# An experts stage on eight cores: last two down products in other banks, last remainder in four pieces, statistics between the last row sums

## The chip, the cores and the metric

One Trainium2 chip, all eight cores. Each core computes one quarter of the tokens of one of two batches (for the stages that need earlier tokens it computes those too); the cores do not talk to each other. The time is microseconds on the device, of the slowest core, and a run's result is the median of its executions.

Engine names as the profile has them: PE is TensorE (PEld its weight loads), DVE is VectorE, ACT is ScalarE, POOL is GpSimd, SP is SyncE, which issues the DMAs.

## The reference

Four layers follow one another, each with a residual and a row normalisation behind it: a state-space mixer, a ternary feed-forward, a linear attention with memories, and a mixture of experts. The change touches the last one alone:

```python
logits = xt @ Wr.T + bias
probs = softmax(logits)
topk_val, topk_idx = top_k(probs, 2)
w = topk_val / (sum(topk_val) + 1e-9)
g = einsum('th,ehi->tei', xt, Wg)          # 16 experts, h = 256, i = 128
u = einsum('th,ehi->tei', xt, Wu)
y = einsum('tei,eih->teh', silu(g) * u, Wd)
routed = sum of w * y over the two chosen
shared = silu(xt @ sWg) * (xt @ sWu) @ sWd
x = layernorm(x + routed + shared)
```

## The kernel before

`experts_phase` handles a core's 512 tokens as one group of four chunks of 128. All 17 experts (16 routed ones and the shared one, `E1` = 17) are computed for all tokens; the weight of an expert that a token did not choose is zero. So there are no gathers: expert `e` is a fixed sequence.

- PE: `ps_g[:, s]` and `ps_u[:, s]` (128 hidden x 512 tokens, one bank each, `s` alternates from expert to expert) from the gate and up weights. Every fp32 product is three matmuls with high and low parts (`product3`, L71 to L76), so 12 matmuls of 512 columns for an expert.
- ACT: `sil` = SiLU of `ps_g` (L2019), later `h_hi`, the rounded copy of `h` (L2029).
- DVE: `h` = `ps_u` x `sil` (L2140).
- POOL: `h_lo` = `h` - `h_hi`, one operation over 512 columns (L2052).
- PE again: the down product, four chunks of 128 tokens x 256 outputs, three matmuls each, 12 of 256 columns, all into the one tile `ps_out` (four chunks of 256 fp32 columns, two banks).
- DVE again: the row sums, `row[c] = ps_out[c] * weight[c, e] + row[c]`, four operations (L2157).

The order on each engine is written out by hand, as a software pipeline over two loop indices: `body(i, k)` runs for the group before, the current one and the next one at once, and inside it goes over `e`. In step `e` PE does gate and up of expert `e` and then the down product of expert `e - 2`; DVE likewise does `h` of `e` and the sums of `e - 2`; ACT makes `h_hi` of `e - 1`. `n` counts the steps through, so the last two down products (experts 15 and 16) fall into steps 0 and 1 of the call after the last group, where no gate and up work is left. In step 2 of that call DVE takes the row statistics (`bn_stats`, L2122), then aggregates them (L2127), computes the inverse deviation in ten small dependent operations (L2106, L97, L102 to L104), and writes the normalised rows (L2134); SP stores them in two halves (L1944).

Engines are joined by semaphores that count up. Ahead of a down product PE waits for `h_lo_ready` (POOL's remainder is there) and for `sum_ready` (DVE has read the product before it out of `ps_out`). Ahead of the sums DVE waits for `down_done`. `h_hi` and `h_lo` have two buffers, so ACT and POOL wait for `down_done` of the expert two before. Below, "product 15" is the down product of expert 15 (the last routed one), "sums 15" its row sums; expert 16 is the shared one.

Of the kernel before, what the change touches and what calls it, by code (L numbers as in the profile page):

```python
# [9 lines left out]
F32 = mybir.dt.float32  # L10
# [1878 lines left out]
def experts_phase(nc, ins, u_own, experts, out, stored):  # L1889


    with ExitStack() as ctx:
# [18 lines left out]
        ps_g, ps_u = b.ps("ps_g", [P, 2, 512]), b.ps("ps_u", [P, 2, 512])  # L1911
        ps_turn, ps_out = b.ps("ps_turn", [P, KD, 512]), b.ps("ps_out", [P, 4, D])
        ps_logits = ps_turn[:, 0, 0:4 * E]
        (ident_in, const_in, wr_ready, zeroed, xn_ready, turned, x_hi_ready, x_lo_ready, logits_done, logits_read, logits_turned, route_step,
         exp_ready, g_done, u_done, sil_ready, h_ready, h_hi_ready, h_lo_ready, down_done,
         sum_ready, bn_done, stat_done, dev_step, row_ready) = (b.sem(n) for n in (
# [33 lines left out]
        def _(pe):  # L1950
            def body(i, k):
# [3 lines left out]
                for e in range(E1):  # L1955
# [22 lines left out]
                        m.then_inc(logits_turned, 1)  # L1978
                    if (cur if e >= 2 else prev):
                        ee = (e - 2) % E1  # L1980
                        pe.wait_ge(h_lo_ready, n - 1)
                        wait(pe, sum_ready, 4 * (n - 2))
                        for c in range(4):
                            toks = slice(c * P, (c + 1) * P)
                            m = product3(nc, ps_out[:, c], h_hi[:, s, toks], h_lo[:, s, toks], d_hi[:, ee], d_lo[:, ee], True, True)
                        m.then_inc(down_done, 1)
                    if nxt:
                        if e in (3, 5):
                            d = (e - 3) // 2
# [49 lines left out]
        @block.gpsimd  # L2039
        def _(pool):  # L2040
            pool.wait_ge(wr_ready, 1)
            nc.gpsimd.tensor_tensor(wr_lo[:], wr_raw[:], wr_hi[:].bitcast(F32), ALU.subtract).then_inc(wr_ready, 1)

            def body(i, k):
                cur = exists(i, k)[1]
                for e in range(E1):
                    n = E1 * (2 * i + k) + e
                    s = (k + e) % 2
                    if cur:
                        pool.wait_ge(h_hi_ready, n + 1)  # L2050
                        wait(pool, down_done, n - 1)
                        nc.gpsimd.tensor_tensor(h_lo[:, s], h[:, s], h_hi[:, s].bitcast(F32), ALU.subtract).then_inc(h_lo_ready, 1)  # L2052

            run(pool, body)

        @block.vector
        def _(v):
# [7 lines left out]
            def route(g, slot, part):  # L2065
# [30 lines left out]
                if part == 4:  # L2096
# [2 lines left out]
                    wait(v, sum_ready, 4 * E1 * (g - 1))  # L2099
                    link(nc.vector.tensor_tensor(weight[:, slot, :, 0:E], first[:], over(chosen, E), ALU.mult))  # L2100

            def deviation(g, part):

                link = Chain(v, dev_step, DEV * g + max(0, 3 * part - 1))
# [6 lines left out]
            def body(i, k):  # L2111
# [3 lines left out]
                for e in range(E1):  # L2115
                    n = E1 * g + e
                    s = (k + e) % 2
                    if prev:
                        if e == 2:
                            v.wait_ge(sum_ready, 4 * E1 * g)  # L2120
                            for c in range(4):
                                nc.vector.bn_stats(bn[:, c], row[:, ns, c]).then_inc(bn_done, 1)  # L2122
                            v.wait_ge(bn_done, 4 * g)

                            nc.vector.tensor_copy(bn_copy[:], bn[:, 3, 0:1])
                            for c in range(4):
                                nc.vector.bn_aggr(stats[:, c], bn[:, c]).then_inc(stat_done, 1)  # L2127
# [20 lines left out]
                                route(g, k, part)  # L2148
                    if (cur if e >= 2 else prev):
                        ee, slot = (e - 2) % E1, k if e >= 2 else ns  # L2150
                        v.wait_ge(down_done, n - 1)
                        wait(v, sum_ready, 4 * (n - 2))
                        if ee == 0:
                            v.wait_ge(route_step, ROUTE)
                        for c in range(4):
                            before = xn[:, slot, c] if ee == 0 else row[:, slot, c]
                            nc.vector.scalar_tensor_tensor(row[:, slot, c], ps_out[:, c], weight[:, slot, c, ee:ee + 1], before,  # L2157
                                                           ALU.mult, ALU.add).then_inc(sum_ready, 1)
                    if nxt:
                        if e == 2:  # L2160
                            for c in range(4):
# [151 lines left out]
```

## Time and profile before

| | |
|---|---|
| time, median of 3 runs | 772.87 us (770.99 to 773.34) |
| the profiled execution's own time | 772.61 us |
| its span, slowest core (core 7) | 770.8 us |
| spans of cores 0 to 7 | 762.7, 762.5, 766.8, 763.3, 756.4, 768.2, 758.5, 770.8 us |
| busy on core 7: PE, DVE, ACT, POOL | 81%, 74%, 47%, 45% |
| experts stage on core 7 | from 669 us to the end |

How to read the rows below. A span runs from a core's first instruction to its last; the time of an execution is a little longer than the slowest span. In the order-of-time view a row is a start, a duration, the engine, the line, the operation with the tiles it writes and reads, their shapes, and how many like it follow each other; a bracket tells how long the engine had been idle and what it waited for. Operations of one engine overlap a little, so the step from start to start is shorter than the duration. The end of a matmul is modelled. In the view by stretches, a row is a stretch with its length, then for PE, PEld, DVE, ACT and POOL the busy time and the number of instructions, then the granted clock of TensorE as a share of its full speed, the share of the DMA engines, and GB/s. 1.00 is 2.4 GHz, 0.50 is 1.2 GHz.

### The profile page before, as it was taken

To read this page: it belongs to the slowest core of one execution; us is meant where nothing else is said; L and a number is where in the kernel's file an instruction comes from. 1 tells how busy PE (TensorE), PEld (TensorE's weight loads), DVE (VectorE), ACT (ScalarE), POOL (GpSimd) and SP (SyncE) were. 2 spreads that over 40 slices of the span, in tenths; PEclk is the share of its full clock that TensorE was granted. 3 is DMA by queue.
4 is the path that set the end of the run, shared out by engine and by line. 5 is a ranking of instruction groups with operands and counts; after the bars stand their busy time and mean duration, and the time that the engine had idled before them with its cause. 6 is when DMAs were issued, how large, how long until landed. Compare 5 with 4: busy or idle time off the path is not lost. (4 is left out here: it accounts for less than half of the span.)

```text
span 770.8 us, 14259 instructions; the slowest of 8 cores (756.4 to 770.8 us)
## 1 busy us (share of the span) xinstructions
PE 623.1 (81%) x5218; PEld 487.5 (63%) x5218; DVE 570.4 (74%) x1165; ACT 358.8 (47%) x645; POOL 345.7 (45%) x299
## 2 busy tenths in 40 slices
PE   5767979799898999988884289986996857489992
PEld 5546656577666776666653268876885744368882
DVE  2795999859998699977784498765997668445555
ACT  3765666546465666655442154432783302231220
POOL 4745676537655556757775030000653407112321
PEclk9998999989799999999998579997996779588998
DMA  8101000000000000004000500004331000000000
GB/s 242 73 20 32 14 13 7 11 12 13 5 13 12 14 14 12 13 6 143 14 13 9 180 1 1 1 1 144 95 123 31 2 1 0 6 0 2 1 1 28
DMA packets 32325, 25.48 MB, mean 33 GB/s; under 512 B 16264, under 2 KB 27972, under 8 KB 32256
## 3 DMA queue, kind: packets, MB, share of 16 engines
q1 hardware_dynamic: 30640, 22.97, 10.3%
q10 hardware_dynamic: 1616, 1.61, 0.7%
q8 instruction: 42, 0.69, 0.4%
q14 instruction: 27, 0.22, 0.1%
HBM read 23.24 MB, written 1.31 MB: 32 GB/s over the span
## 5 line engine op out<-in xcount | busy, mean ns | idle before, releaser
L729 POOL TENSOR_TENSOR mix_decay<-mix_decay,mix_cb 128x512 f32<-128x512 f32 x128 | 169.1, 1345 | 22.9 <-ACT mix_cb L588 15.4
L807 DVE SCALAR_TENSOR_TENSOR mix_xbc<-mix_ps_proj,keep_small,mix_xbc 128x512 f32<-128x512 f32 x144 | 107.9, 749 | 11.2 <-ACT mix_xbc L617 7.1
L581 ACT ACTIVATE mix_decay<-mix_ps_decay 128x1024 f32<-128x1024 f32 x64 | 65.6, 1025 | 44.2 <-PE mix_ps_decay L449 42.7
L74 PE MATMUL mix_ps_proj<-keep_x_hi,keep_w_hi 128*128 128x512 f32 x128 | 61.2, 478 | 14.0 <-DVE mix_xbc L807 11.1
L891 DVE TENSOR_TENSOR mix_state<-mix_state,mix_sums 64x256 f32<-64x256 f32 x64 | 43.3, 676 | 18.9 <-PE mix_ps_off L468 17.6
L76 PE MATMUL mix_ps_proj<-keep_x_hi,keep_w_lo 128*128 128x512 f32 x128 | 54.1, 423 | 0.0
L75 PE MATMUL mix_ps_proj<-keep_x_lo,keep_w_hi 128*128 128x512 f32 x128 | 54.0, 421 | 0.0
L2052 POOL TENSOR_TENSOR moe_h_lo<-moe_h,moe_h_hi 128x512 fp32r<-128x512 f32 x17 | 21.9, 1288 | 63.7 <-ACT moe_h_hi L2029 63.7
L559 ACT ACTIVATE mix_turned_y<-mix_ps_misc 128x256 f32<-128x256 f32 x64 | 24.6, 384 | 54.8 <-PE mix_ps_misc L323 54.5
L323 PE MATMUL mix_ps_misc<-mix_decay,mix_x_blocks 128*32 128x128 f32 x1024 | 42.4, 284 | 9.3 <-POOL mix_decay L729 7.8
L829 DVE SCALAR_TENSOR_TENSOR mix_xbc<-mix_th,mix_xbc 128x512 f32<-128x512 f32 x48 | 47.8, 995 | 2.8 <-ACT mix_th L597 2.8
L617 ACT ACTIVATE mix_xbc<-mix_ps_proj,keep_small 128x512 f32<-128x512 f32 x48 | 37.3, 778 | 22.4 <-PE mix_ps_proj L76 21.9
L906 DVE TENSOR_TENSOR mix_y<-mix_y,mix_ps_diag 64x128 f32<-64x128 f32 x128 | 36.2, 283 | 14.9 <-PE mix_ps_diag L435 11.9
L74 PEld LDWEIGHTS mix_ps_proj<-keep_x_hi,keep_w_hi 128*128 128x128 f32 x128 | 26.1, 204 | 25.1 <-issue 10.1
L743 POOL TENSOR_TENSOR mix_d_over_dt<-mix_d_over_dt,keep_d_row 128x64 f32<-128x64 f32 x16 | 5.1, 320 | 81.8 <-DVE mix_d_over_dt L867 81.8
L323 PEld LDWEIGHTS mix_ps_misc<-mix_decay,mix_x_blocks 128*32 128x32 f32 x1024 | 24.8, 111 | 26.1 <-issue 15.3
L1327 POOL COPY sum_v_ones<-sum_before_own 128x16 f32<-128x16 f32 x12 | 5.2, 439 | 79.9 <-DMA sum_before_own<-before_own 79.3
L449 PE MATMUL mix_ps_decay<-keep_mov,keep_stat 94*128 94x512 bf16 x128 | 39.1, 387 | 0.2 <-ACT mix_decay L581 0.2
L2157 DVE SCALAR_TENSOR_TENSOR moe_row<-moe_ps_out,moe_weight,moe_row 128x256 f32<-128x256 f32 x64 | 26.6, 477 | 14.6 <-PE moe_ps_out L76 14.6
L468 PE MATMUL mix_ps_off<-mix_state,mix_xbc 128*64 128x128 f32 x256 | 35.8, 284 | 0.5 <-DVE mix_state L897 0.5
L1319 POOL TENSOR_TENSOR experts_gu_lo<-sum_gu_raw,experts_gu_hi 128x512 fp32r<-128x512 f32 x17 | 24.6, 1448 | 25.2 <-ACT experts_d_hi L1289 25.1
L2019 ACT ACTIVATE moe_sil<-moe_ps_g 128x512 f32<-128x512 f32 x17 | 10.2, 599 | 51.8 <-PE moe_ps_g L76 51.8
(405 smaller groups left out, 1867.9 us busy)
## 6 DMA issues: line engine op xcount, KB each, us to landing
sum_gu_raw<-w_gate_up SPq DMA_DIRECT2D x8, 512.0 KB, 3.9
keep_mov<-parts_scratch SPq DMA_DIRECT2D x192, 4.0 KB
all_u<-x_groups SPq DMA_DIRECT2D x4, 512.0 KB, 10.1
mix_xbc<-w_proj SPq DMA_DIRECT2D x4, 512.0 KB, 11.1
mix_x_res<-x SPq DMA_DIRECT2D x16, 128.0 KB, 2.1
sum_d_raw<-w_down SPq DMA_DIRECT2D x8, 256.0 KB, 4.2
keep_stat<-parts_scratch SPq DMA_DIRECT2D x96, 8.0 KB
mix_xbc<-w1T SPq DMA_DIRECT2D x1, 768.0 KB, 6.7
```

Source lines behind the costliest of these rows:

```text
L74: nc.tensor.matmul(out, l_hi, r_hi, start=first, stop=False)
L75: nc.tensor.matmul(out, l_hi, r_lo, start=False, stop=False)
L76: return nc.tensor.matmul(out, l_lo, r_hi, start=False, stop=last)
L323: mm = nc.tensor.matmul(stage[32 * k:32 * k + 32, t * P:(t + 1) * P], x_blocks[:, q % 2, h:h + 2].rearrange("z h b p -> z (h b p)"), decay ...
L449: mm = nc.tensor.matmul(ps_decay[:, t, :], stat[:, k, g, :], mov[:, k, g * 512:(g + 1) * 512], start=True, stop=True)
L581: nc.scalar.activation(decay[:, m % 2], ps_decay[:], ACT.Exp).then_inc(exp_done, 1)
L617: nc.scalar.activation(xbc[:, j, at:at + GROUP], projected, ACT.Identity, bias=conv_b[:, j:j + 1], scale=conv_w[:, j, 0:1]).then_inc(begun, 1)
L729: mm = nc.gpsimd.tensor_tensor(d4[:, t], d4[:, t], cb[:, sc % 2, g:g + 1, :].broadcast_to([P, 8, Q]), ALU.mult)
L807: mm = nc.vector.scalar_tensor_tensor(to, ps_proj[:, tile % 2], conv_w[:, j, 3 - d:4 - d], to, ALU.mult, ALU.add)
L829: nc.vector.scalar_tensor_tensor(to, th[:, tile % 2], 1.0, to, ALU.add, ALU.mult).then_inc(final, 1)
L891: nc.vector.tensor_tensor(st, st, el.broadcast_to([64, 4, 8, HP]), ALU.mult).then_inc(state_ready, 1)
L906: nc.vector.tensor_tensor(to, to, pairs[Q * a:Q * a + Q, :, a, blk, :], ALU.add).then_inc(assembled, 1)
```

## The change

The tiles of experts 15 and 16 move: `product_of(n, c)` gives `ps_out` for experts 0 to 14, and for the last two the gate and up banks of the expert itself, `ps_g[:, n % 2]` for chunks 0 and 1 and `ps_u[:, n % 2]` for chunks 2 and 3. With that PE no longer waits for `sum_ready` ahead of products 15 and 16. POOL makes expert 16's `h_lo` in four operations of 128 columns, each of which raises `h_lo_ready`, and PE waits for them chunk by chunk. Product 16 raises `down_done` after chunk 1 and again after chunk 3; DVE waits for the first ahead of chunk 0's sum and for the second ahead of chunk 2's. The four `bn_stats` move from step 2 of the closing call into step 1, where each follows the sum of the next chunk: sum 0, sum 1, statistics 0, sum 2, statistics 1, sum 3, statistics 2, statistics 3. The order of PE's two waits for experts 0 to 14 is exchanged.

```diff
+        def product_of(n, c):
+
+            if n < E1 - 2:
+                return ps_out[:, c]
+            return (ps_g, ps_u)[c // 2][:, n % 2, (c % 2) * D:(c % 2 + 1) * D]
+
+        LAST = E1 - 1
...
                     if (cur if e >= 2 else prev):
                         ee = (e - 2) % E1
-                        pe.wait_ge(h_lo_ready, n - 1)
-                        wait(pe, sum_ready, 4 * (n - 2))
+                        if ee < LAST - 1:
+                            wait(pe, sum_ready, 4 * (n - 2))
+                        if ee < LAST:
+                            pe.wait_ge(h_lo_ready, n - 1)
                         for c in range(4):
                             toks = slice(c * P, (c + 1) * P)
-                            m = product3(nc, ps_out[:, c], h_hi[:, s, toks], h_lo[:, s, toks], d_hi[:, ee], d_lo[:, ee], True, True)
-                        m.then_inc(down_done, 1)
+                            if ee == LAST:
+                                pe.wait_ge(h_lo_ready, LAST + c + 1)
+                            m = product3(nc, product_of(n - 2, c), h_hi[:, s, toks], h_lo[:, s, toks], d_hi[:, ee], d_lo[:, ee], True, True)
+                            if c == 3 or ee == LAST and c == 1:
+                                m.then_inc(down_done, 1)
...
                         wait(pool, down_done, n - 1)
-                        nc.gpsimd.tensor_tensor(h_lo[:, s], h[:, s], h_hi[:, s].bitcast(F32), ALU.subtract).then_inc(h_lo_ready, 1)
+                        for toks in ([slice(c * P, (c + 1) * P) for c in range(4)] if e == LAST else [slice(0, 512)]):
+                            nc.gpsimd.tensor_tensor(h_lo[:, s, toks], h[:, s, toks], h_hi[:, s, toks].bitcast(F32), ALU.subtract)\
+                                .then_inc(h_lo_ready, 1)
...
+            def row_statistics(slot, c):
+
+                v.wait_ge(sum_ready, 4 * LAST + c + 1)
+                nc.vector.bn_stats(bn[:, c], row[:, slot, c]).then_inc(bn_done, 1)
+
...
                         if e == 2:
-                            v.wait_ge(sum_ready, 4 * E1 * g)
-                            for c in range(4):
-                                nc.vector.bn_stats(bn[:, c], row[:, ns, c]).then_inc(bn_done, 1)
                             v.wait_ge(bn_done, 4 * g)
...
-                        v.wait_ge(down_done, n - 1)
+                        if ee < LAST:
+                            v.wait_ge(down_done, n - 1)
                         wait(v, sum_ready, 4 * (n - 2))
...
                         for c in range(4):
                             before = xn[:, slot, c] if ee == 0 else row[:, slot, c]
-                            nc.vector.scalar_tensor_tensor(row[:, slot, c], ps_out[:, c], weight[:, slot, c, ee:ee + 1], before,
+                            if ee == LAST and c % 2 == 0:
+                                v.wait_ge(down_done, LAST + c // 2 + 1)
+                            nc.vector.scalar_tensor_tensor(row[:, slot, c], product_of(n - 2, c), weight[:, slot, c, ee:ee + 1], before,
                                                            ALU.mult, ALU.add).then_inc(sum_ready, 1)
+                            if ee == LAST and c:
+                                row_statistics(slot, c - 1)
+                        if ee == LAST:
+                            row_statistics(slot, 3)
```

## Rows read from the trace of the kernel before

**Rows 1.** Spans and mean granted clock of the fastest and slowest core.
```profile
core 4: 756.4 us, clock 0.904
...
core 7: 770.8 us, clock 0.903
```

**Rows 2.** Chain that ended last, core 7: start, length, what.
```profile
753.38 1.67 DVE moe_row L2157 x4
...
762.04 1.42 DVE moe_bn L2122 x4
763.48 0.15 DVE moe_bn_copy L2125
```

**Rows 3.** Order of time on PE and DVE, core 7, 748 to 762 us.
```profile
748.97 0.40 PE L74 MATMUL moe_ps_g<-moe_x_hi,experts_gu_hi 128*128 128x512 f32 x1
...
753.06 0.28 PE L76 MATMUL moe_ps_out<-experts_d_hi,moe_h_lo 128*128 128x256 f32 x1
755.18 0.35 PE L74 MATMUL moe_ps_out<-experts_d_hi,moe_h_hi 128*128 128x256 f32 x1 [1.84 <-DVE moe_row L2157]
...
756.54 0.28 PE L76 MATMUL moe_ps_out<-experts_d_hi,moe_h_lo 128*128 128x256 f32 x1
...
756.86 1.66 DVE L2157 SCALAR_TENSOR_TENSOR moe_row<-moe_ps_out,moe_weight,moe_row 128x256 f32<-128x256 f32 x4 [1.83 <-PE moe_ps_out L76]
760.34 1.66 DVE L2157 SCALAR_TENSOR_TENSOR moe_row<-moe_ps_out,moe_weight,moe_row 128x256 f32<-128x256 f32 x4 [1.82 <-PE moe_ps_out L76]
```

**Rows 4.** Order of time on POOL and ACT, core 7, the last remainders.
```profile
751.77 1.29 POOL L2052 TENSOR_TENSOR moe_h_lo<-moe_h,moe_h_hi 128x512 fp32r<-128x512 f32 x1 [2.92 <-ACT moe_h_hi L2029]
...
753.43 0.63 ACT L2029 ACTIVATE moe_h_hi<-moe_h 128x512 fp32r<-128x512 f32 x1 [1.74 <-PE moe_ps_out L76]
754.14 1.27 POOL L2052 TENSOR_TENSOR moe_h_lo<-moe_h,moe_h_hi 128x512 fp32r<-128x512 f32 x1 [1.08 <-ACT moe_h_hi L2029]
```

**Rows 5.** Groups of POOL instructions by shape: busy us, mean ns, idle before.
```profile
L743 POOL TENSOR_TENSOR mix_d_over_dt<-mix_d_over_dt,keep_d_row 128x64 f32<-128x64 f32 x16 | 5.1, 320 | 81.8 <-DVE mix_d_over_dt L867 81.8
...
L1816 POOL TENSOR_TENSOR mem_fine<-mem_fine,mem_prod 128x256 f32<-128x256 f32 x4 | 3.0, 741 | 0.3
```

**Rows 6.** Order of time on DVE and POOL, core 7, attention's last pass.
```profile
652.75 1.38 DVE L1868 SCALAR_TENSOR_TENSOR mem_mix<-mem_fine,mem_choice,mem_prod 128x256 f32<-128x256 f32 x1
654.06 0.41 DVE L1872 BATCH_NORM_STATS2 mem_bn<-all_u_own 128x6 f32<-128x256 f32 x1
...
657.41 0.48 DVE L1868 SCALAR_TENSOR_TENSOR mem_mix<-mem_fine,mem_choice,mem_prod 128x256 f32<-128x256 f32 x1
657.80 0.42 DVE L1872 BATCH_NORM_STATS2 mem_bn<-all_u_own 128x6 f32<-128x256 f32 x1
658.14 0.41 DVE L1877 TENSOR_TENSOR mem_mix<-mem_mix,att_head_gate 128x256 f32<-128x256 f32 x1
...
652.59 1.26 POOL L1812 TENSOR_TENSOR mem_pair_sum<-mem_prod 128x512 f32<-128x512 f32 x1 [1.21 <-DVE mem_prod L1857]
653.93 0.79 POOL L1814 TENSOR_TENSOR mem_fine<-mem_pair_sum 128x256 f32<-128x256 f32 x1
```

**Rows 7.** Order of time on DVE, core 7, feed-forward: statistics behind their own sum.
```profile
503.37 0.42 DVE L1140 TENSOR_TENSOR all_u<-ffn_ps_out,ffn_xn 128x256 f32<-128x256 f32 x1
503.82 0.43 DVE L1142 BATCH_NORM_STATS2 ffn_bn<-all_u 128x6 f32<-128x256 f32 x1
504.29 0.15 DVE L1145 COPY ffn_bn_copy<-ffn_bn 128x1 f32<-128x1 f32 x1
```

**Rows 8.** Core 0: product 16 as a stretch, and its sums.
```profile
748.39:751.33 2.94, 2.90 (x12) 2.61 (x12) 0.00 (x0) 0.00 (x0) 0.00 (x0) 0.50 0.00 0
...
751.33 1.66 DVE L2157 SCALAR_TENSOR_TENSOR moe_row<-moe_ps_out,moe_weight,moe_row 128x256 f32<-128x256 f32 x4 [3.08 <-PE moe_ps_out L76]
```

**Rows 9.** Core 7: PE's restart after expert 0's sums, and the stretch from it.
```profile
694.39 0.55 PE L74 MATMUL moe_ps_out<-experts_d_hi,moe_h_hi 128*128 128x256 f32 x1 [3.12 <-DVE moe_row L2157]
...
694.39:700.07 5.68, 5.68 (x20) 5.00 (x20) 2.11 (x5) 0.19 (x1) 0.00 (x0) 0.50 0.00 1
```

## The prediction

> **What bounds the kernel now.** I read four views, in this order. First the list of cores: all eight run the same program on different tokens, and the time is that of the slowest, core 7; core 4 ends 14.4 us earlier [rows 1]. So a change counts only by what it does on core 7, or on whichever core is last. Second the chain of waits at its end: in the last 17 us it alternates between VectorE (DVE) and TensorE (PE) [rows 2]. The reader is to see a strict relay. DVE adds the four row sums of expert 14 (1.66 us from 753.38), PE restarts 0.14 us after their end (755.18 [rows 3]), multiplies for expert 15, DVE adds those, PE restarts, and only then come expert 16's sums, the statistics, the Newton steps and the store. Third the order of time of PE and DVE there: until expert 14's product (last matmul at 753.06) PE runs without a gap; after it it idles 1.84 us before each product, and DVE idles 1.83 us before expert 15's sums [rows 3]. The cause is in the code: the down products of all experts go to the one tile `ps_out`, and PE waits on `sum_ready` until DVE has read it. Fourth ACT and POOL there: the last `h_hi` (ACT, 753.43) waits for product 14, because it reuses its buffer, and the last `h_lo` (POOL, 754.14 + 1.27) follows it; `h_lo` of expert 15 was ready at 751.77 + 1.29 = 753.06 [rows 4]. Neither is late for anything today: PE comes for them at 755.18 and two microseconds and more after that.
>
> **The change part by part, on core 7.** All times below are its own.
>
> Removed: PE's two waits for DVE. Product 15 goes to `ps_g`/`ps_u` index 1, product 16 to index 0. Those banks were last read by the SiLU and the gate-up multiply of the same expert, and `h_lo` of an expert, for which PE still waits, comes after both. So product 15 can start when PE has issued product 14 and `h_lo` 15 is there: 753.06 + 0.12 = 753.18 by the first, 753.06 + 0.14 (the restart of PE after DVE's end at 755.04, the nearest case for POOL to PE) = 753.20 by the second. From first matmul to first sum is 756.86 - 755.18 = 1.68 us [rows 3], hence product 15 is readable at 754.88. DVE is free from sums 14 only later. A block of four sums with the step to a dependent instruction takes 762.04 - 760.34 = 1.70 us, which is 753.38 + 1.70 = 755.08. PE has 0.20 us in hand, thin but positive, and on this stretch DVE becomes the bound.
>
> Product 16 now depends on POOL. The whole-tile `h_lo` would end at 755.41; the edit cuts it in four, `h_lo_ready` rising with each. No row shows a 128x128 piece. The nearest are 128x64 at 320 ns and 128x256 at 741 ns [rows 5], with the whole 128x512 at 1.27 us; these two are the ends, and the straight line between them gives 0.32 + (0.741 - 0.320) / 3 = 0.46 us at 128 columns, which I take. Four pieces then end at 754.60, 755.06, 755.52 and 755.98, 0.57 us later than the whole one did, which is POOL's loss, but the first piece is 0.81 us earlier. PE starts chunk 0 after product 15's issue (753.20 + 12 x 0.116 = 754.59) or piece 0 plus 0.14 (754.74), whichever is later, and the other chunks with their pieces, 0.46 us apart; a chunk's three matmuls take 0.35 us, so they fit between. From a chunk's last matmul to the sum is 756.86 - 756.54 = 0.32 us. Chunks 0 and 1 are readable at 755.06 + 0.14 + 0.23 + 0.32 = 755.75, chunks 2 and 3 at 756.67. DVE wants the first pair at 755.08 + 1.70 = 756.78 and the second after two sums and a statistic, near 757.96. Both are early by over 1 us, so the pieces and their waits cost nothing; that cover ends if a piece takes over 0.78 us ((757.96 - 0.32 - 0.23 - 0.14 - 754.14) / 4).
>
> What queues behind the new waits: on POOL nothing, these are its last instructions; on PE the later chunks of the same product alone, wanted by DVE alone; on ACT nothing. For experts 0 to 14 PE's two waits only change places, and PE leaves when the later is met, so nothing. No DMA is issued by a moved step; SP waits for `row_ready` and just starts earlier.
>
> Moved: the four `bn_stats` from behind the block of sums to between them. Between the two places DVE has no other instruction. Count and duration stay; new are three waits of a statistic for a sum that is one instruction old, and two waits for half products. Is that free? The nearest row with this pattern, a multiply-add, a `bn_stats` on a row summed before it, and another elementwise operation, steps by 0.39 and 0.34 us (657.41, 657.80, 658.14) [rows 6], no more than in blocks, (1.70 + 1.44) / 8 = 0.39 [rows 2, 3]. The dear end is a statistic that waits for the sum right before it: 0.45 us and 0.47 us to the next [rows 7], hence 4 x 0.92 = 3.68 for the eight against 3.14 now, 0.54 more. I take zero, as every statistic but the last follows a different sum, and the last has one instruction between as well.
>
> A second cost could come from the longer POOL work. A multiply-add with two SBUF inputs took 1.38 us beside a POOL operation against 0.48 alone, yet a `bn_stats` at 654.06 took 0.41 beside the next one, from 653.93 [rows 6]. The sums read PSUM and one SBUF row, and block 14 ran its full pace, 1.66 us, over POOL's last `h_lo`. So: zero. The Trainium skill (GPSIMD Engine Reference, Key points) says that GpSimd shares its SBUF interfaces with VectorE and contends with VectorE instructions that have two SBUF inputs or a 2-port mode. By that rule neither sums nor statistics are held here and the sum stands; only if statistics counted as such and POOL still ran would they be stretched.
>
> The sum. From the first sum of 14 to the small copy after the statistics: now 763.48 - 753.38 = 10.10 us; after, 1.70 + 1.70 + 3.14 = 6.54 us. The saving is 3.56 us, the two returns of 1.78 us each. After that copy the chain (aggregates, Newton steps, normalised rows, store) is unchanged and slides as a whole. Next late is DVE, which from 753.38 works without a gap to its end. The span goes from 770.8 to 767.2, the profiled execution's time from 772.61 (1.8 us around the span) to 769.05. The median of the three runs, 772.87, is 0.26 above that execution; I take the saving from the median: 769.3 us, 0.46% less.
>
> **The rivals.**
> - Larger gain. On core 0 the last product ran at half clock (granted 0.50, the 1.2 GHz level), after two idle stretches of PE, and DVE idled 3.08 us in place of 1.83 [rows 8]; cores 1 and 4 show the same. The change takes those idle stretches away. If the core that decides the time was among them in most executions, the gain is 3.56 + 1.25 = 4.8 us: 768.0. Against: in the profiled execution the last four to end (7, 5, 2, 3) kept full clock.
> - Half clock sooner. If the level fell at the start of product 15, it would be readable at 753.20 + 2.94 (core 0's first matmul at 748.39 to its sum at 751.33 [rows 8]) = 756.14, DVE 1.06 us late; product 16 would still hide. Gain 2.5: 770.4. Against: every fall in these rows came after PE had idled, and the new order leaves no gap over 0.15 us. The Trainium skill (TensorE: Matmul & The Clock Gate, section What's actually happening) has the throttled level as the default that activity releases; by it this rival falls and the larger gain rises. The trace agrees so far: 0.50 on core 7 behind its 3.12 us of idle time [rows 9].
> - POOL becomes the bound. If a quarter costs as much as a whole (1.27), pieces end at 759.22, chunk 3 is readable 0.14 + 0.23 + 0.32 later at 759.91, a sum and two statistics follow (0.42 + 0.35 + 0.38), the copy starts at 761.06 in place of 759.92: 770.4. It decides from 0.78 us a piece; [rows 5] speak against it.
> - DVE pays for its waits: 0.54 less gain, 769.8.
> - It does not do what it says: some wait still holds PE until sums 14 are done. 772.9. Against: no condition on `sum_ready` is left on that path.
> - Slower than before. The one long stall of PE ahead of the tail is at 694.39: 3.12 us for expert 0's sums, at one of the waits that change places, and after it core 7 ran at 0.50 for 5.68 us [rows 9]. At full pace the 12 short and 7 long matmuls in it take 12 x 0.116 + 7 x 0.234 = 3.03 us (steps in the tail: product 15's from 755.18 to 756.54, 11 steps and a short start, and the 12 of gate and up 16 from 748.97 to product 14 at 751.78 [rows 3]), so such a stretch costs 2.65 us. Were the half-clock stretch made longer, the result would be slower from 18 more long matmuls on (3.56 us by 0.43 less 0.234 each), one and a half experts: 773 to 776. Against: the order of two waits doesn't change when the later is met, and core 7 pays this already.
>
> **How the numbers follow.** Forecast 0.65, larger gain 0.10, half clock sooner 0.04, POOL 0.06, DVE's waits 0.08, not as said 0.03, slower 0.04. A time scatters too: the three runs lie 1.9 below to 0.5 above their median. From 768.0 less 1.0 up to 770.4 plus 1.0, the range is 767.0 to 771.4. A measurement of this kernel can tell about 0.3% (2.3 us) from no change; the forecast is 1.3 us beyond that, and scatter brings part of it and of the 770.4 cases inside. Faster 0.80, same 0.16, slower 0.04.
>
> **What would show it.** Right: sums 15 and 16 start with no idle time, product 15 begins within 0.2 us of product 14's end with `ps_g` and `ps_u` as outputs, POOL has four pieces near 0.46 us, the copy comes 6.5 us after the first sum of 14, all cores at granted 1.00 to the last product. Wrong: idle time of DVE before sums 15 (PE late or slow) or in the last eight instructions (POOL), steps of 0.45 us between sum and statistic, or a body before 753 that differs in length by more than 2 us, where the gain would drown.

## The result, and the profile after

The kernel with the change takes 768.83 us, the median of 19 runs, against 772.66 us of the kernel before, also 19 runs. The ratio is 0.9955, 95% interval 0.9933 to 0.9977: 3.5 us less, between 1.8 and 5.2. Some runs, three of the 19 with the change, one of the 19 before and a few further on, were 3% to 6% longer with the cores of one die at a lower clock, and they count in the medians but not in the ratios.

The profiled execution took 768.68 us; its slowest core is core 1 with a span of 766.9 us, against core 7 with 770.8 before. The heads of its page:

```profile
span 766.9 us, 14260 instructions; the slowest of 8 cores (751.3 to 766.9 us)
PE 626.2 (82%) x5218; PEld 488.7 (64%) x5218; DVE 571.0 (74%) x1165; ACT 358.3 (47%) x645; POOL 344.2 (45%) x302
```

POOL has three instructions more, and DVE the same number: the same work stands in another order. The order of time on PE, core 1, shows how products 14, 15 and 16 now follow one another:

```profile
752.78 0.28 PE L76 MATMUL moe_ps_out<-experts_d_hi,moe_h_lo 128*128 128x256 f32 x1
752.90 0.33 PE L74 MATMUL moe_ps_g<-experts_d_hi,moe_h_hi 128*128 128x256 f32 x1
...
754.23 0.28 PE L76 MATMUL moe_ps_u<-experts_d_hi,moe_h_lo 128*128 128x256 f32 x1
754.38 0.38 PE L74 MATMUL moe_ps_g<-experts_d_hi,moe_h_hi 128*128 128x256 f32 x1
...
755.98 0.28 PE L76 MATMUL moe_ps_u<-experts_d_hi,moe_h_lo 128*128 128x256 f32 x1
```

No bracket stands there where [rows 3] had 1.84 us of idle time. The product that had been restarted 2.12 us after the last matmul of product 14 (753.06 to 755.18) starts 0.12 us after it. POOL's last remainder (in place of the last of [rows 4]) and DVE's order of time on the same core:

```profile
753.87 1.72 POOL L2066 TENSOR_TENSOR moe_h_lo<-moe_h,moe_h_hi 128x128 fp32r<-128x128 f32 x4 [1.08 <-ACT moe_h_hi L2042]
```

```profile
753.10 1.66 DVE L2177 SCALAR_TENSOR_TENSOR moe_row<-moe_ps_out,moe_weight,moe_row 128x256 f32<-128x256 f32 x4 [0.65 <-PE moe_ps_out L76]
754.86 0.88 DVE L2177 SCALAR_TENSOR_TENSOR moe_row<-moe_ps_g,moe_weight,moe_row 128x256 f32<-128x256 f32 x2
755.65 0.86 DVE L2177 SCALAR_TENSOR_TENSOR moe_row<-moe_ps_u,moe_weight,moe_row 128x256 f32<-128x256 f32 x2
756.55 0.88 DVE L2177 SCALAR_TENSOR_TENSOR moe_row<-moe_ps_g,moe_weight,moe_row 128x256 f32<-128x256 f32 x2
757.34 0.42 DVE L2120 BATCH_NORM_STATS2 moe_bn<-moe_row 128x6 f32<-128x256 f32 x1
...
759.56 0.15 DVE L2142 COPY moe_bn_copy<-moe_bn 128x1 f32<-128x1 f32 x1
```

The bracket ahead of the first sums is the last idle time that DVE has. From here to the normalised rows the chain that ended last holds nothing but DVE, where the kernel before had PE's products between DVE's blocks.

The span can be cut in three at two instructions that both kernels have, the first sum of expert 14 and the copy behind the statistics. I call the time between them the tail:

| slowest core | to the first sum of 14 | tail | copy to the end | span |
|---|---|---|---|---|
| before, core 7 | 753.38 | 10.10 | 7.32 | 770.80 |
| after, core 1 | 753.10 | 6.46 | 7.34 | 766.90 |

Of the 3.9 us between the spans, 3.64 are the tail. The other 0.28 are in the part ahead of it, which on these same two kernels ranges from 737 to 753 us over the cores; that it is so small here is chance, as the last part of the account below shows. The tail is the sharper measure by far: after the change it is 6.46 or 6.47 us on all eight cores. Before it was 10.10 to 10.15 on five and 11.35 to 11.46 on cores 0, 1 and 4, whose last product ran at half clock. The experiments are read by it, and the whole times decide only where whole versions are compared.

### The profile page after: what moved, and what is told of

It reads as the page before. It is cut to its first block and busy times, and to the rows that moved or that the text cites. A ratio compares the mean times of both kernels' runs of the same rounds, so it can differ in the third digit from the quotient of the medians.

```text
span 766.9 us, 14260 instructions; the slowest of 8 cores (751.3 to 766.9 us)
## 1 busy us (share of the span) xinstructions
PE 626.2 (82%) x5218; PEld 488.7 (64%) x5218; DVE 571.0 (74%) x1165; ACT 358.3 (47%) x645; POOL 344.2 (45%) x302
## 5 line engine op out<-in xcount | busy, mean ns | idle before, releaser
L2066 POOL TENSOR_TENSOR moe_h_lo<-moe_h,moe_h_hi 128x512 fp32r<-128x512 f32 (+1 forms) x20 | 22.4, 1126 | 60.7 <-ACT moe_h_hi L2042 60.7
L1064 ACT ACTIVATE ffn_sig<-ffn_ps_gate 128x512 f32<-128x512 f32 x24 | 14.3, 598 | 40.6 <-PE ffn_ps_up L1017 40.6
```

## The experiments

My theory: DVE had been waiting for PE twice, both waits go with the banks, and pieces, half signal and interleaved statistics are cover for product 16 or small change. The rivals give them a good part of the gain, or put a cost of POOL or of DVE's new waits in it.

### The parts by themselves

**Only the banks.** The remainder in one piece, one signal of product 16, statistics in a block behind the sums. Each statistic still waits for its own sum alone; in the kernel before all four waited for the last sum:

```diff
-                                pe.wait_ge(h_lo_ready, LAST + c + 1)
+                                pe.wait_ge(h_lo_ready, LAST + 1)
-                            if c == 3 or ee == LAST and c == 1:
+                            if c == 3:
-                        for toks in ([slice(c * P, (c + 1) * P) for c in range(4)] if e == LAST else [slice(0, 512)]):
+                        for toks in [slice(0, 512)]:
-                            if ee == LAST and c:
-                                row_statistics(slot, c - 1)
-                            row_statistics(slot, 3)
+                            for c in range(4):
+                                row_statistics(slot, c)
```

> Only the banks change: products 15 and 16 go to the gate and up banks; the last remainder stays one operation, product 16 signals once, and the statistics stand in a block behind the sums. The measure is the tail of each core: from the first sum of expert 14 to the small copy behind the statistics (10.10 us before at full clock, 6.46 us after). My theory (the two returns of PE to DVE were nearly the whole gain, the rest is cover): product 16 starts when the whole remainder is there, 2.37 us after the first sum of 14 (753.87 + 1.29 + 0.08 less 753.10 plus little), is readable 1.68 later at 4.05, DVE wants it at 3.45, so 0.6 us of idle time ahead of sums 16 and a tail of 4.05 + 3.14 = 7.2 us (6.9 if the restart is faster). Rival (the pieces and the interleaved statistics carry a good part of it): a tail near 8 us. Rival (POOL's pieces only cost): 6.5.

The tail was 6.87 to 6.89 us on all cores. DVE's order of time on core 1 has one wait left, ahead of sums 16:

```profile
752.95 1.66 DVE L2177 SCALAR_TENSOR_TENSOR moe_row<-moe_ps_out,moe_weight,moe_row 128x256 f32<-128x256 f32 x4 [0.65 <-PE moe_ps_out L76]
...
756.84 0.88 DVE L2177 SCALAR_TENSOR_TENSOR moe_row<-moe_ps_g,moe_weight,moe_row 128x256 f32<-128x256 f32 x2 [0.47 <-PE moe_ps_u L76]
757.63 0.87 DVE L2177 SCALAR_TENSOR_TENSOR moe_row<-moe_ps_u,moe_weight,moe_row 128x256 f32<-128x256 f32 x2
758.41 1.39 DVE L2120 BATCH_NORM_STATS2 moe_bn<-moe_row 128x6 f32<-128x256 f32 x4
759.84 0.15 DVE L2142 COPY moe_bn_copy<-moe_bn 128x1 f32<-128x1 f32 x1
```

So this version has 10.10 - 6.89 = 3.21 of the 3.64 us. Not all of that is the banks: from the start of sums 16 to the statistics it takes 758.41 - 756.84 = 1.57 us, where the kernel before took 762.04 - 760.34 = 1.70, because the first statistic no longer waits for the instruction right before it. The 7.2 of the expectation came from a slip in its first term (753.87 + 1.29 + 0.08 less 753.10 is 2.14 and not 2.37); with 2.14 it is 2.14 + 1.68 + 3.14 = 6.96. The three steps were 2.09, 1.80 and 3.00, so that this sum comes near the 6.89 in part because its errors cancel.

**Without the pieces.** The half signal and the interleaved statistics stay:

```diff
-                                pe.wait_ge(h_lo_ready, LAST + c + 1)
+                                pe.wait_ge(h_lo_ready, LAST + 1)
-                        for toks in ([slice(c * P, (c + 1) * P) for c in range(4)] if e == LAST else [slice(0, 512)]):
+                        for toks in [slice(0, 512)]:
```

> The change without the four pieces: the last remainder is one operation of 512 columns; the half signal of product 16 and the interleaved statistics stay. Theory: with the half signal DVE needs only chunks 0 and 1 at 3.45 us after the first sum of 14, and these are readable at 2.14 + 0.08 + 0.3 + 0.23 + 0.32, near 3.3: the tail stays at 6.5 us, the pieces earn nothing once the halves are there. Rival (the pieces are what hides product 16): idle time ahead of sums 16 and a tail of 6.9 us or more.

6.45 to 6.47 us on all eight cores: the same as the whole change.

**Without the half signal.** The pieces and the interleaved statistics stay:

```diff
-                            if c == 3 or ee == LAST and c == 1:
+                            if c == 3:
-                            if ee == LAST and c % 2 == 0:
-                                v.wait_ge(down_done, LAST + c // 2 + 1)
+                            if ee == LAST and c == 0:
+                                v.wait_ge(down_done, LAST + 1)
```

> The change without the half signal: product 16 signals once, after chunk 3; pieces and interleaved statistics stay. Theory: the last piece ends 2.49 us after the first sum of 14, chunk 3 is readable 0.70 later at 3.2, DVE wants it at 3.45: tail 6.5 us. So either cover alone is enough. Rival (both are needed): 6.7 us or more, with idle time ahead of sums 16.

6.46 or 6.47 us on all eight. Pieces and half signal are two covers for the same hole, the 0.47 us of idle time of the first experiment. Either one closes it, and the second earns nothing.

**Only the statistics**, on the kernel before:

```diff
-                            v.wait_ge(sum_ready, 4 * E1 * g)
-                            for c in range(4):
-                                nc.vector.bn_stats(bn[:, c], row[:, ns, c]).then_inc(bn_done, 1)
...
+                            if ee == E1 - 1 and c:
+                                v.wait_ge(sum_ready, 4 * (E1 - 1) + c)
+                                nc.vector.bn_stats(bn[:, c - 1], row[:, slot, c - 1]).then_inc(bn_done, 1)
+                        if ee == E1 - 1:
+                            v.wait_ge(sum_ready, 4 * E1)
+                            nc.vector.bn_stats(bn[:, 3], row[:, slot, 3]).then_inc(bn_done, 1)
```

> The kernel before with one edit: the four statistics stand between the last row sums. Theory: DVE has the same eight instructions, so the tail goes from 10.10 to about 10.0 us (the interleaved block took 3.01 us in the change against 3.14 in the two blocks). Rival (each new wait costs a step): 10.4 to 10.6 us. Cores whose last product runs at half clock show some 1.25 us more in either case.

9.97 to 10.00 us on seven cores and 11.24 on core 0, which had the half clock: 0.12 us gained. The tail, cut at the start of sums 16, shows where each part of the gain lies:

| | first sum of 14 to sums 16 | sums 16 to the copy | tail |
|---|---|---|---|
| before, core 7 | 6.96 | 3.14 | 10.10 |
| only the statistics, core 1 | 6.98 | 3.00 | 9.98 |
| banks only, core 1 | 3.89 | 3.00 | 6.89 |
| the change, core 1 | 3.45 | 3.01 | 6.46 |

The banks bring 6.96 - 3.89 = 3.07 us, either cover 3.89 - 3.45 = 0.44 (the 0.47 of idle time less the usual step to the next block), and the statistics 3.14 - 3.01 = 0.13, 3.64 together. The 0.13 come from the narrower wait and not from the place: the version with only the banks has its statistics in a block behind the sums and the same 3.00.

### Which product has to move

**Product 15 alone.** Product 16 goes back to `ps_out` and waits for sums 14:

```diff
-            if n < E1 - 2:
+            if n != E1 - 2:
-                        if ee < LAST - 1:
-                            wait(pe, sum_ready, 4 * (n - 2))
+                        if ee != LAST - 1:
+                            wait(pe, sum_ready, 4 * min(n - 2, LAST - 1))
```

> The change with product 15 alone in other banks; product 16 goes back to the old tile and waits for sums 14, not for sums 15, since those are what it overwrites. Theory: one spare tile is enough. Product 16 starts at 1.66 + 0.14 = 1.80 us after the first sum of 14, chunks 0 and 1 are readable near 2.8, DVE wants them at 3.45: tail (first sum of 14 to the small copy) 6.46 us as in the whole change. Rival (each product needs its own banks, 1.78 us each): 8.2 us.

6.46 or 6.47 us on all eight cores. PE waited 0.29 to 0.31 us for sums 14 and DVE never noticed (core 3):

```profile
754.73 0.38 PE L74 MATMUL moe_ps_out<-experts_d_hi,moe_h_hi 128*128 128x256 f32 x1 [0.30 <-DVE moe_row L2177]
```

**Product 16 alone.** Product 15 stays in `ps_out` and waits for sums 14:

```diff
-            if n < E1 - 2:
+            if n < E1 - 1:
-                        if ee < LAST - 1:
+                        if ee < LAST:
```

> The change with product 16 alone in other banks; product 15 stays in the old tile and waits for sums 14. Theory: one return of PE to DVE is back: product 15 readable at 1.80 + 1.68 = 3.48, sums 15 end at 5.17, product 16 readable before that, statistics as in the change: tail 3.48 + 1.69 + 3.01 = 8.2 us. Rival (one spare tile is enough whichever product gets it): 6.46.

8.12 or 8.13 us on all cores, 1.66 more than the change. DVE waits once, ahead of sums 15 (core 7):

```profile
758.84 1.66 DVE L2177 SCALAR_TENSOR_TENSOR moe_row<-moe_ps_out,moe_weight,moe_row 128x256 f32<-128x256 f32 x4 [1.76 <-PE moe_ps_out L76]
```

The two runs together say what was wrong with the kernel before: one tile for a producer and a consumer. A second one for product 15 is all that is needed, and the banks of product 16 are spare.

### How far the covers reach

**POOL late by two operations**, 128x512 each, into a tile that nobody reads:

```diff
+                        if e == LAST:
+                            for turn in range(2):
+                                nc.gpsimd.tensor_tensor(late[:, turn], h[:, s], h_hi[:, s].bitcast(F32), ALU.subtract)
```

> The change with two more POOL operations of 128x512 ahead of the four pieces, into a tile that nobody reads; the pieces come 2 x 1.29 = 2.58 us later. Theory (the pieces have slack, product 16 is wanted at 3.45 us after the first sum of 14): piece 1 ends at 1.63 + 2.58 = 4.21, chunks 0 and 1 are readable 0.70 later at 4.91, 1.46 us late; later chunks hide; tail 6.46 + 1.46 = 7.9 us. Rival (the path through POOL bounds the change already): 6.46 + 2.58 = 9.0. Rival (slack of over 2.6 us): 6.46.

The tails were 7.96 to 8.10 us on cores 2, 3 and 4, near the 7.9 expected, and 8.28 to 8.60 on the other five. On the first three DVE idles 1.46 us ahead of sums 16 (1.45 on core 3), the loss that was worked out. What the sum did not hold is the clock. Behind PE's idle stretch of 2.3 us it fell to half on all eight cores: on cores 0, 1, 5, 6 and 7 before the first pair of chunks was done, on cores 2, 3 and 4 about 1 us after the start of product 16, so that only its later chunks were slow. Product 16's start on core 4 and on core 5:

```profile
757.34 0.38 PE L74 MATMUL moe_ps_g<-experts_d_hi,moe_h_hi 128*128 128x256 f32 x1 [2.32 <-POOL moe_h_lo L2070]
757.57 0.28 PE L75 MATMUL moe_ps_g<-experts_d_lo,moe_h_hi 128*128 128x256 f32 x1
```

```profile
743.10 0.58 PE L74 MATMUL moe_ps_g<-experts_d_hi,moe_h_hi 128*128 128x256 f32 x1 [2.33 <-POOL moe_h_lo L2070]
743.48 0.41 PE L75 MATMUL moe_ps_g<-experts_d_lo,moe_h_hi 128*128 128x256 f32 x1
```

On core 5 the granted clock is 0.50 from 743.50 on, so its first pair of chunks came 0.61 us later still; on core 4 it is 0.65 over the 3 us from 757.50. The slack of the pieces is real, and past it PE idles and loses its clock besides. The stretches, core 4 and then core 5 ahead of and behind its idle time:

```profile
757.50:760.50 3.00, 2.13 (x12) 1.83 (x12) 2.01 (x6) 0.00 (x0) 1.04 (x3) 0.65 0.00 0
```

```profile
739.00:740.60 1.60, 1.60 (x15) 1.56 (x13) 1.24 (x4) 0.63 (x1) 0.52 (x2) 1.00 0.00 0
743.50:746.50 3.00, 2.52 (x12) 2.23 (x11) 1.65 (x5) 0.00 (x0) 0.79 (x2) 0.50 0.00 0
```

**Each statistic right behind its own sum:**

```diff
-                            if ee == LAST and c:
-                                row_statistics(slot, c - 1)
-                        if ee == LAST:
-                            row_statistics(slot, 3)
+                            if ee == LAST:
+                                row_statistics(slot, c)
```

> The change with each statistic right behind the sum it reads (sum 0, statistics 0, sum 1, ...). Theory: a statistic that waits for the sum right before it costs 0.45 us and 0.47 to the next, as in the feed-forward stage, so 4 x 0.92 = 3.68 us in place of 3.01: tail 7.1 us. Rival (the wait is free there too): 6.5 us.

6.97 to 6.99 us, 0.52 more than the change. From a sum to its own statistic is 0.50 us and on to the next sum 0.35 (core 1), where the change has 0.39 and 0.34:

```profile
755.96 0.43 DVE L2120 BATCH_NORM_STATS2 moe_bn<-moe_row 128x6 f32<-128x256 f32 x1
756.31 0.47 DVE L2177 SCALAR_TENSOR_TENSOR moe_row<-moe_ps_g,moe_weight,moe_row 128x256 f32<-128x256 f32 x1
756.81 0.43 DVE L2120 BATCH_NORM_STATS2 moe_bn<-moe_row 128x6 f32<-128x256 f32 x1
```

One instruction between the two is what the stagger of the change buys: 0.13 us for each of the four, as much as the kernel before lost once, ahead of its first statistic.

### The clock of the last product

**The kernel before with PE kept busy** while it waits, by matmuls whose result nobody reads:

```diff
+                        if ee >= E1 - 2:
+                            for c in range(14):
+                                nc.tensor.matmul(ps_turn[:, 1, 0:D], x_hi[:, 0, 0, 0:P], gu_hi[:, 0, 0], start=True, stop=True)
```

> The kernel before, with 14 matmuls of 256 columns that nobody reads ahead of products 15 and 16 each, in the time in which PE waits for DVE (14 x 0.116 = 1.62 us in 1.84 us). Theory (the half clock of the last product comes from PE's idle stretches, and the change takes it away by closing them): all eight cores keep granted 1.00 to the last product, every tail (first sum of 14 to the small copy) is 10.1 us and none 11.3, while the whole program is otherwise the kernel before. Rival (the level falls there for another reason, such as the other cores ending): two or three cores of eight still show 11.3 us.

All eight tails were 10.10 to 10.12 us; in the kernel before three of eight were 11.3 to 11.5. The granted clock is 1.00 from product 15 to the end of product 16 on all eight; core 0:

```profile
744.10:745.90 1.80, 1.60 (x14) 1.53 (x14) 0.15 (x1) 0.00 (x0) 0.55 (x1) 1.00 0.00 0
...
749.40:751.00 1.60, 0.13 (x2) 0.00 (x0) 1.43 (x4) 0.00 (x0) 0.00 (x0) 1.00 0.00 0
```

Eight cores alone would be thin evidence, since the version with only the statistics moved, which has both idle stretches, shows half clock on one core of eight. But in nine profiled executions of versions that leave PE no idle stretch over 0.7 us there (the change twice, the banks only, no pieces, no half signal, product 15 alone, statistics behind their own sums, and the two of the next part) the granted clock was 1.00 over the whole of product 16 on all 72 cores. Together with the late POOL, where an idle stretch of 2.3 us brought it back on all eight, this puts the half clock of [rows 8] down to PE's idle stretches and not to what the other cores do. The change closes them, so a core with half clock before gains 11.35 - 6.46 = 4.9 us. In the profiled executions none of the slowest cores was such a one; the others are not known.

### A version that goes on

The one idle time that DVE has left, 0.65 us ahead of sums 14, is a wait for four chunks of which it needs one. So products 14 and 15 signal after chunk 1 too, with a semaphore of their own:

```diff
-                            if c == 3 or ee == LAST and c == 1:
+                            if c == 1 and ee >= LAST - 2:
+                                m.then_inc(half_done, 1)
+                            if c == 3:
...
-                        if ee < LAST:
+                        if ee < LAST - 2:
                             v.wait_ge(down_done, n - 1)
...
-                            if ee == LAST and c % 2 == 0:
-                                v.wait_ge(down_done, LAST + c // 2 + 1)
+                            if ee >= LAST - 2 and c == 0:
+                                v.wait_ge(half_done, ee - LAST + 3)
+                            if ee >= LAST - 2 and c == 2:
+                                v.wait_ge(down_done, ee + 1)
```

> A further version: products 14 and 15 signal DVE after chunk 1 as well, so that DVE adds chunks 0 and 1 while PE multiplies chunks 2 and 3. Measured from the start of the last gate-up multiply (7.81 us to the small copy in the change). Theory (DVE is the bound from sums 14 on, and its only idle time left is the 0.65 us ahead of sums 14): chunks 0 and 1 of product 14 are readable 0.65 us after that start, DVE is free at 0.73, so the first sum comes at 0.73 in place of 1.35 and the copy at 7.2 us; whole time 0.6 us less than the change, under what timing can resolve. Rival (then PE or POOL bounds the later sums and gives it back): 7.8 us with idle time ahead of sums 15 or 16.

From the last gate-up multiply to the copy 7.10 or 7.11 us on all cores, against 7.80 or 7.81: 0.70 gained, 0.63 of it the idle time (the first sum comes 0.72 after the multiply's start in place of 1.35), and the rest between blocks 14 and 15 (last section).

```profile
753.35 0.69 DVE L2159 TENSOR_TENSOR moe_h<-moe_ps_u,moe_sil 128x512 f32<-128x512 f32 x1 [1.20 <-ACT moe_sil L2034]
754.07 1.66 DVE L2181 SCALAR_TENSOR_TENSOR moe_row<-moe_ps_out,moe_weight,moe_row 128x256 f32<-128x256 f32 x4
755.76 0.88 DVE L2181 SCALAR_TENSOR_TENSOR moe_row<-moe_ps_g,moe_weight,moe_row 128x256 f32<-128x256 f32 x2
```

**The normalised rows shared with ACT**, on top of that:

```diff
+                            nc.vector.scalar_tensor_tensor(neg[:], stats[:, :, 0], -1.0, dev[:], ALU.mult, ALU.mult).then_inc(neg_ready, 1)
+                            for c in (0, 2):
                                 nc.vector.tensor_scalar(row[:, ns, c], row[:, ns, c], stats[:, c, 0:1], dev[:, c:c + 1],
...
+                        act.wait_ge(neg_ready, 1)
+                        for c in (1, 3):
+                            nc.scalar.activation(row[:, ns, c], row[:, ns, c], ACT.Identity, bias=neg[:, c:c + 1], scale=dev[:, c:c + 1])\
+                                .then_inc(row_act, 1)
```

> The version with more halves, and the last normalised rows shared: DVE does chunks 0 and 2, ACT chunks 1 and 3 as scale and bias, for which DVE makes the negative product of mean and deviation first (one small operation, 0.2 us). Theory: DVE's four rows took 1.38 us, now 0.2 + 0.1 + two of ACT at 0.4 each = 1.1 us, so from the last gate-up multiply to the end 0.3 us less than in the version with more halves (15.13 us in the change, 14.5 there, 14.2 here). Rival (ACT starts late, by a table load or its wait): no gain or a loss of 1 us and more.

From the multiply's start to the end it took 14.54 to 14.58 us on the eight cores, against 14.42 to 14.45 in the version without it: 0.12 us lost where 0.3 were expected to be gained. ACT needs 1.09 us for its two chunks, 0.55 each where I had 0.4, and begins behind a small operation and a restart. So on core 7 the last row is ready 0.09 us sooner, 3.94 us behind the copy in place of 4.03, but the first store waits for ACT's first chunk and is issued at 3.54 in place of 3.41. The second is issued at 4.03 in place of 4.06, and still the end comes later, so it seems to go with the first; no run tests that.

```profile
759.04 1.09 ACT L2054 ACTIVATE moe_row<-moe_row,moe_neg,moe_dev 128x256 f32<-128x256 f32 x2 [7.92 <-DVE moe_neg L2158]
```

**The change once more**, on the same chip:

> The change itself, timed on the same chip beside the two versions: 0.9955 of the kernel before, within 0.003; tails of 6.46 us on all cores, 7.81 from the last gate-up multiply to the copy, 15.1 to the end. The versions with more halves lie 0.6 to 0.9 us under it if their tails carry through to the time.

| against the kernel before on that chip | ratio | 95% interval | runs |
|---|---|---|---|
| the change | 0.9959 | 0.9938 to 0.9979 | 12 |
| with more halves | 0.9924 | 0.9896 to 0.9951 | 6 |
| with more halves, rows shared | 0.9948 | 0.9928 to 0.9969 | 11 |

All three beat the kernel before. The intervals of the three overlap, so whole times do not tell them apart; that more halves are 0.70 us better than the change is read from the traces alone. The version with more halves is the one to keep.

## Why the prediction was right, point by point

**The time.** Predicted 769.3 us from 772.87, measured 768.83 with 772.66 before, inside the range; a saving of 3.56 against 3.5 by the ratio. With an interval of 1.8 to 5.2 us so close a match is luck, and the tail is the test: it was to go from 10.10 to 6.54 and went to 6.46.

**PE's restart.** Product 15 was to start at 0.14 us behind POOL's end; it started at 752.90, 0.12 behind product 14's last matmul, at PE's own pace. It was readable about 754.23 + 0.32 = 754.55, 0.31 us ahead of the first sum of 15, where the prediction had 0.20 in hand.

**DVE as the next bound.** Right, and shown twice: with no idle time of DVE in eight cores of the change, and by POOL late, which cost 1.46 us for a shift of about 2.5 and not the whole of it on the three cores whose clock held through the first pair of chunks. Two terms of the sum were slightly off, in opposite directions: from block 14 to 15 it took 1.76 us and not 1.70, and sums with statistics 3.01 and not 3.14. From block 15 to 16 it was 1.69.

**The pieces.** A piece took 1.72 / 4 = 0.43 us where the prediction took 0.46, and the four end 0.45 later than the whole would. That they cost nothing was right. The prediction did not ask whether they bring anything, and the runs answer that: nothing, beside the half signal.

**The banks of product 16.** The prediction counted two returns of 1.78 us for two moved products. The sum was near (3.07 for the banks and 0.44 for a cover), the picture behind it was not quite: both returns go when product 15 alone moves, since product 16 then waits for sums 14 in time in which DVE is busy anyway.

**The statistics.** That the three waits are free was right with the stagger, and the dear end of 0.54 us, from the feed-forward stage, was right for the case it describes: 0.52. But the prediction took zero for the move, and it is a gain of 0.13 us: its 3.14 held one such wait already, that of the first statistic for the last sum, and the change has none.

**POOL beside DVE.** Block 14 took its 1.66 us over the pieces, the multiply-adds there read one operand from PSUM, and no statistic met a piece. By the Trainium skill (GPSIMD Engine Reference, Key points) that case is not one of contention, and the trace agrees.

**The rival of a larger gain.** Its mechanism is real (three cores of the kernel before), but in the profiled executions the cores that set the time did not have it; its 4.8 us lie inside the interval of the ratio, so the whole times alone do not refute it. By the Trainium skill (TensorE: Matmul & The Clock Gate, section What's actually happening), activity is what lifts the throttle; the filled wait agrees, with 1.00 on all eight cores.

**The step that missed.** "For experts 0 to 14 PE's two waits only change places, and PE leaves when the later is met, so nothing." It is not nothing. Behind expert 0's sums PE's idle time is 3.12 or 3.13 us on all eight cores before and 3.03 or 3.04 after (the versions keep to the order they were made with), the first matmul after it is 0.03 to 0.04 longer, and so the next one comes 0.05 to 0.06 us sooner. That is too small to be seen in the time, and there is only one such stall ahead of the tail.

**The rival of a slower kernel.** From the end of expert 0's sums to the first sum of 14 the five cores with full clock there take 56.51 or 56.52 us before and 56.44 or 56.45 after. The half-clock stretch of [rows 9] costs 2.6 us (59.13 on core 7 before, 59.04 on core 4 after), near the 2.65 of the prediction; in each of the two executions two cores have the whole of it and one loses 1.5 us, so it did not grow. Core 7, the slowest before, had it, and core 1, the slowest after, had not. That these two are still within 0.28 us of each other ahead of the tail is chance.

## What to carry to other kernels

When two engines take turns at one tile at the end of a kernel, count the returns and look for any tile that is already dead there; one spare is enough to break the relay, and the busier of the two becomes the bound. Let a VectorE instruction wait for the one before the last rather than the last, which here saved 0.13 us each time. Of several covers for the same wait, try each alone: here the second earned nothing. Where spans scatter by a per cent and more, measure a local change between two instructions that both kernels have, on all cores: here that resolved 0.05 us, where the interval of the timing is 1.7 us to either side.

## What was not expected of the hardware

**The order of two waits shows.** Where two waits stand ahead of an instruction and the one met last is written first, the engine restarts sooner, PE by 0.09 us and DVE by 0.06 to 0.07. On PE, the chain from DVE's end to the first matmul is 0.14 us with the late wait written second (core 1 before: 684.63 + 1.66 to 686.43), and 0.06 with it first (core 1 after: 694.99 + 1.66 to 696.71). It is the same on every core: 0.15 us or just below in the three profiled executions with the old order, 0.05 to 0.06 in the eleven with the new. On DVE, sums 15 of the change have the late wait (its own `sum_ready`) second and start 0.10 us behind the block before; sums 16, and sums 15 in the version with more halves, have it first and start 0.04 and 0.03 behind; what else they wait for differs too, so DVE's case is the weaker one. The chain of the change names a queue instruction in the gap ahead of sums 15, and that of the version with more halves names none there:

```profile
753.10 1.67 DVE moe_row L2177 x4
754.77 0.03 issue
754.79 0.02 DVEq L42
754.82 0.04 issue
754.86 0.62 DVE moe_row L2177 x2
```

It fits that the first wait is an instruction of its own and the second rides on the operation. No run shows that, so the cause stays argued.

**Half clock in a tail of ten microseconds.** Two idle stretches of PE of 1.83 us, as in the kernel before, brought it for the whole of product 16 on three of eight cores in one execution and on one of eight with the statistics moved, at 1.25 to 1.36 us each. One stretch of 1.75 us (product 16 alone moved) brought it on none of eight. One of 2.3 us (POOL late) brought it on all eight, on five of them soon enough for 0.3 to 0.6 us more idle time of DVE. Which cores it takes, and how far into the product it comes, differs from one execution to the next.
